# Attention row sums: pair sums added in SBUF by accumulating DMAs, one run of matmuls per block, three score banks

## What was changed

- `pair_sum` of pairs 0 and 2 stays in `pair_sum`; that of pairs 1 and 3 goes to a new tile `quad_sum` (two blocks deep). GpSimd then issues a DMA that adds `pair_sum` (1 MB) onto `quad_sum`, two per block. The last block adds nothing this way.
- TensorE has one run for the sums per block, over the two halves of `quad_sum`, in pair 3 of the next block, instead of one per pair. It writes into a bank of `scores`; ScalarE takes it out after the first exponential of that pair. `acc_sum` is gone, and its bank is the third of `scores`.
- Sums, reciprocals and the normalisation come one block later. The normalisation is behind pair 2 instead of pair 0.
- A step on TensorE is now one score tile, the transposed scores of one head, one score tile; the run with v is after step 2 in even pairs, after step 3 in odd ones. Before, a pair began with two score tiles in a row, and the run with v stood behind step 1 and the run for the sums behind step 3.
- Score tiles, maxima and splits that no block needs are left out at the end (48 of 2096 score tiles).

```diff
-        pair_sum = m.sb("pair_sum", [P, 2, 4, CH])
+        pair_sum, quad_sum = m.sb("pair_sum", [P, 2, 4, CH]), m.sb("quad_sum", [P, 2, 2, 4, CH])
...
-        scores = m.ps("scores", [P, 2, CH])
-        acc, acc_sum = m.ps("acc", [P, CH]), m.ps("acc_sum", [P, CH])
+        scores = m.ps("scores", [P, 3, CH])
+        acc = m.ps("acc", [P, CH])
...
+        place, by_dve = {}, [n + 1 for n in range(FIRST)]
+        for blk in range(BLOCKS + 1):
+            for p, n in ((p, n) for p in range(4) for n in range(8)):
+                if blk + 1 + p // 2 < BLOCKS:
+                    place[blk, "tile", p, n] = len(by_dve)
+                    by_dve.append(by_dve[-1] + 1)
+                if (p, n) == (2, 5) and blk + 1 < BLOCKS:
+                    place[blk, "maxima"] = len(by_dve)
+                    by_dve.append(by_dve[-1] + 1)
+                if (p, n) == (3, 1) and blk > 0:
+                    place[blk, "sums"] = len(by_dve)
+                    by_dve.append(by_dve[-1])
+        sums_at = {u: key[0] for key, u in place.items() if key[1] == "sums"}
...
                     for p in range(4):
-                        pair = blk * 4 + p
                         for j in (0, 2):
-                            if j == 0:
-                                pool.wait_ge(s_sum, pair + 1)
+                            if j == 0 and p % 2 == 0 and blk > 0:
+                                pool.wait_ge(s_quad[p // 2], blk * 16)
+                            if j == 0 and p % 2 == 1 and blk > 1:
+                                pool.wait_ge(s_sum, blk - 1)
                             pool.wait_ge(s_exp, blk * 16 + (p * 4 + j + 4))
-                            pool.tensor_tensor(pair_sum[:, p % 2, j:j + 2, :], probT[:, p % 2, j:j + 2, 0, :], probT[:, p % 2, j:j + 2, 1, :],
+                            out = pair_sum[:, p // 2] if p % 2 == 0 else quad_sum[:, blk % 2, p // 2]
+                            pool.tensor_tensor(out[:, j:j + 2, :], probT[:, p % 2, j:j + 2, 0, :], probT[:, p % 2, j:j + 2, 1, :],
                                                ALU.add).then_inc(s_pre, 2)
-                            if t % 2 == 1 and (p, j) in ((2, 0), (3, 2)):
+                            if t % 2 == 1 and i + 1 < TURNS and (p, j) in ((2, 0), (3, 2)):
                                 low_part(i * 2 + (2 + t // 2), 0 if p == 2 else 1)
-                        if p == 0:
+                        if p % 2 == 1 and blk + 1 < BLOCKS:
+                            pool.wait_ge(s_pre, blk * 16 + (p * 4 + 12))
+                            pool.dma_start(quad_sum[:, blk % 2, p // 2], pair_sum[:, p // 2], accum_op=ALU.add).then_inc(s_quad[p // 2], 16)
+                        if p == 2:
                             normalise(blk, t, i)
...
+                        if p == 0 and n == 6 and blk >= 2:
+                            reciprocals(blk)
...
+                            if step == 2:
+                                evacuate_pv(blk)
+                            if p == 3 and j == 0 and blk > 0:
                                 evacuate_sums(blk)
...
+            def bank_free(u):
+
+                if u - 3 in sums_at:
+                    pe.wait_ge(s_sums_out, sums_at[u - 3])
+                elif u >= 3:
+                    pe.wait_ge(s_red, by_dve[u - 3])
...
+                        for j in range(4):
+                            if needed:
+                                make_scores(place[blk, "tile", p, 2 * j], t + 1 + (p >= 2), (p + 2) % 4, 2 * j)
+                            make_scoresT(blk, t, p, j)
+                            if needed:
+                                make_scores(place[blk, "tile", p, 2 * j + 1], t + 1 + (p >= 2), (p + 2) % 4, 2 * j + 1)
+                            if p == 3 and j == 0 and blk > 0:
+                                for o in range(2):
+                                    pe.wait_ge(s_quad[o], blk * 16)
+                                sums(blk, [quad_sum[:, (blk - 1) % 2, o] for o in range(2)])
+                            if j == (2 if p % 2 == 0 else 3):
+                                if p == 1:
+                                    pe.wait_ge(s_raw, blk + 1)
+                                    if t % 2 == 0:
+                                        pe.wait_ge(s_v[t // 2], i * 16 + 16)
+                                pe.wait_ge(s_exp, blk * 16 + (p * 4 + 2))
+                                pv(v_par, last_p, 0)
+                                if p == 2 and blk + 1 < BLOCKS:
+                                    turn_maxima(place[blk, "maxima"], blk + 1)
+                                pv(v_par, last_p, 1).then_inc(s_pv, 1)
+            pe.wait_ge(s_exp, BLOCKS * 16 + 2)
             pv(1, 3, 0)
             pv(1, 3, 1).then_inc(s_pv, 1)
-            pe.wait_ge(s_pre, TURNS * NB * 16 + 8)
-            sums(3).then_inc(s_sum, 1)
+            pe.wait_ge(s_pre, BLOCKS * 16 + 8)
+            sums(BLOCKS, [pair_sum[:, 0], quad_sum[:, 1, 0], pair_sum[:, 1], quad_sum[:, 1, 1]])
```

More of the change, by code:

```diff
@@ L662, in attend @@
         QK = 3 * HD
-        AHEAD = 6
-        USES = 8 * NB + 1
-        FIRST = 8 * AHEAD + 1
+        BLOCKS = TURNS * NB
+        FIRST = 49
         ident, diag16, tri = m.sb("ident", [P, P]), m.sb("diag16", [P, P], F16), m.sb("tri", [P, P], F16)
@@ L693, in attend @@
         s_exp = m.sem("exp")
-        s_pre = m.sem("pair_sum")
+        s_pre, s_quad = m.sem("pair_sum"), m.sems("quad_sum", 2)
         s_pv, s_sum = m.sem("pv"), m.sem("sums")
         s_red = m.sem("reduced")
-        s_raw = m.sem("evacuated")
+        s_raw, s_sums_out = m.sem("pv_evacuated"), m.sem("sums_evacuated")
         s_sd, s_ss = m.sem("sums_stored"), m.sem("sums_spread")
@@ L777, in turn @@
                     blk = i * NB + t
-                    if t == 2:
+                    if t == 2 and not last:
                         wait_apart(sync, s_st, i * (16 * NB) + 32)
@@ L781, in turn @@
                         load_raw(i * 2 + 3, nxt // 2, (nxt % 2) * 2 + 1)
[L782 to L785, removed]
+                        wait_apart(sync, s_pv, blk * 4 + 2)
+                        load_v(0, nxt // 2, (nxt % 2) * 2)
+                    if not first or t >= 2:
+                        spread_sums(blk)
+                        store_recips(blk)
+                        load_recips(blk)
+                    if last and t < NB - 1:
+                        load_max_rows(blk + 1, by_dve[place[blk, "maxima"]], (t + 1) % NB // 2, (t + 1) % 2)
+                    if not last:
+                        load_max_rows(blk + 1, i * (NB * 33) + by_dve[place[t, "maxima"]], (t + 1) % NB // 2, (t + 1) % 2)
                     if t == 1 and not first:
@@ L804, in _ @@
             turn(TURNS - 1, False, True)
-            spread_sums(TURNS * NB)
-            store_recips(TURNS * NB)
-            load_recips(TURNS * NB)
+            for blk in (BLOCKS, BLOCKS + 1):
+                spread_sums(blk)
+                store_recips(blk)
+                load_recips(blk)
             store_oT(TURNS - 1, 1, TURNS * NB + 3)
-            sync.wait_ge(s_in, (2 * TURNS + 2) * 32)
+            sync.wait_ge(s_in, (2 * TURNS + 1) * 32)
             for par in range(2):
@@ L883, in _, with maxima, combine, split_max_rows @@
             dve.tensor_scalar(sc[:, 9:10], sc[:, 5:6], 1 / math.sqrt(HD), None, ALU.mult).then_inc(s_scale, 1)
-            def maxima(base, u, par, j, n):
-                dve.wait_ge(s_mx, base + (u + 1))
-                dve.tensor_reduce(half_max[:, par, j * 4 + n // 2, n % 2:n % 2 + 1], scores[:, u % 2, :], axis=AX.X, op=ALU.max,
+            def maxima(u, par, j, n):
+                dve.wait_ge(s_mx, by_dve[u])
+                dve.tensor_reduce(half_max[:, par, j * 4 + n // 2, n % 2:n % 2 + 1], scores[:, u % 3, :], axis=AX.X, op=ALU.max,
                                   negate=True).then_inc(s_red, 1)
-            def combine(base, u, par):
-                dve.wait_ge(s_red, base + (u + 2))
+            def combine(done, par):
+                dve.wait_ge(s_red, done)
                 dve.tensor_reduce(negmax[:, :], half_max[:, par, :, :], axis=AX.X, op=ALU.min).then_inc(s_cmb, 1)
[L897 to L900, removed]
+            def split_max_rows(u, batch):
+                rows = scores[0:16, u % 3, 0:P]
+                dve.wait_ge(s_mx, by_dve[u])
+                if batch > 0:
                     dve.wait_ge(s_mr, batch * 16)
                 dve.tensor_scalar(max_rows[:, 0, :], rows, 1 / MAX_ROW, None, ALU.mult).then_inc(s_mh, 1)
-                dve.wait_ge(s_mh, 1 if batch is None else batch + 1)
+                dve.wait_ge(s_mh, batch + 1)
                 dve.scalar_tensor_tensor(max_rows[:, 1, :], rows, 1 / MAX_ROW, max_rows[:, 0, :], ALU.mult, ALU.subtract).then_inc(s_red, 1)
             def reciprocals(blk):
-                dve.wait_ge(s_ss, blk * 16 + 16)
+                dve.wait_ge(s_ss, (blk - 1) * 16)
                 dve.sem_inc(s_mark, 1)
@@ L913, in _ @@
```

(111 more changed lines are left out.)

32 lines of the change are left out of this document (11 added, 21 removed).

## The computation

```python
x = x + xattn(layernorm(x), ctx, ctx)     # B=8, S=1024, D=512, 16 heads of 32
#   logits = q k^T / sqrt(32) + log(tril*1e-9 + 1e-9); attn = softmax(logits); out = attn v Wo + bo
x = x + ffn(layernorm(x))                 # D_FF=2048, weights rounded to 8 bits, activations to 16
```

## Where the time went without the edit

| | |
|---|---|
| time, median of 3 runs | 3736.55 us (3736.3 to 3737.51) |
| the profiled execution | 3737.62 us, span 3735.8 us |
| PE busy | 3519.7 us (94%) |
| DVE busy | 2543.3 us (68%) |
| ACT busy | 2123.6 us (57%) |
| POOL busy | 1659.9 us (44%) |
| granted TensorE clock, mean | 0.974 |

### One profiled run, no edit

One profiled execution on the slowest core, in us unless ns is written; L12 is line 12 of the kernel. 1 busy time (PEld: TensorE's weight loads), 2 busy tenths in 40 slices (PEclk: granted clock), 3 DMA queues, 4 the chain that ended last, 5 costly groups with the idle time before them and its releaser, 6 DMA issues. The chain is left out here.

```text
span 3735.8 us, 55200 instructions
## 1 busy us (share of the span) xinstructions
PE 3519.7 (94%) x19292; PEld 1339.5 (36%) x19292; DVE 2543.3 (68%) x4036; ACT 2123.6 (57%) x2469; POOL 1659.9 (44%) x813
## 2 busy tenths in 40 slices
PE   6999996999999999999999999996888999989999
PEld 3444441222322223222232222323443444434444
DVE  7787775777777777777777777775774444467775
ACT  3444431666666666666666666664664555465664
POOL 0000001777777777777777777776661111100000
PEclk8999996999999999999999999998998999989999
DMA  5454534122323233231322323225773454475653
GB/s 192 158 183 163 182 127 118 44 67 78 84 57 86 61 84 80 60 87 56 84 79 67 84 59 84 70 69 204 284 281 147 191 202 182 188 296 202 243 228 112
DMA packets 210974, 496.96 MB, mean 133 GB/s; under 512 B 37964, under 2 KB 71884, under 8 KB 184016
## 3 DMA queue, kind: packets, MB, share of 16 engines
q1 hardware_dynamic: 197748, 444.38, 36.1%
q10 hardware_dynamic: 13056, 50.33, 3.3%
HBM read 256.59 MB, written 186.14 MB: 119 GB/s over the span
## 5 line engine op out<-in xcount | busy, mean ns | idle before, releaser
L889 DVE TENSOR_REDUCE p_half_max<-p_scores 128x1 f32<-128x512 f32 x2096 | 1335.3, 685 | 508.4 <-PE p_scores L1005 492.9
L853 POOL TENSOR_TENSOR p_pair_sum<-p_probT 128x1024 f32<-128x1024 f32 x512 | 1203.8, 2351 | 499.7 <-ACT p_probT L977 499.6
L977 ACT ACTIVATE p_probT<-p_scoresT 128x1024 f32<-128x1024 f32 x1024 | 1008.0, 1023 | 591.7 <-PE p_scoresT L1028 299.3
L1005 PE MATMUL p_scores<-p_kq 96*128 96x512 f16 x2096 | 732.9, 390 | 68.3 <-DMA p_kq<-p_hi_lo 24.7
L1025 PE MATMUL p_scoresT<-p_kq 106*128 106x512 f16 x2048 | 642.5, 380 | 0.0
L1035 PE MATMUL p_acc<-p_probT,p_v 128*32 128x512 f32 x4112 | 507.1, 599 | 0.0
L1005 PEld LDWEIGHTS p_scores<-p_kq 96*128 96x128 f16 x2096 | 161.5, 97 | 832.9 <-DVE p_half_max L889 533.9
L1453 PE MATMUL p_acc<-p_hi,all_win 128*128 128x512 f16 x1024 | 389.7, 381 | 12.9 <-POOL p_lo L1358 12.9
L1453 PE MATMUL p_acc<-p_lo,all_win 128*128 128x512 f16 x1024 | 389.6, 380 | 0.0
L1404 DVE TENSOR_REDUCE p_high<-p_g 128x1 f32<-128x2048 f32 x64 | 146.3, 2286 | 246.6 <-ACT p_g L1435 246.6
L1435 ACT ACTIVATE p_g<-p_acc,p_b_in,p_alpha 128x512 f32<-128x512 f32 x256 | 193.6, 776 | 174.3 <-PE p_acc L1453 174.2
(11 more groups left out here) (187 smaller groups left out, 4257.3 us busy)
## 6 DMA issues: line engine op xcount, KB each, us to landing
h_s<-p_g SPq DMA_DIRECT2D x64, 1024.0 KB, 3.9
p_h<-h_s SPq DMA_DIRECT2D x64, 1024.0 KB, 8.2
p_kq<-p_hi_lo SPq DMA_DIRECT2D x396, 128.0 KB, 2.4
p_x<-x SPq DMA_DIRECT2D x33, 1024.0 KB, 8.1
p_oT<-oT_s SPq DMA_DIRECT2D x36, 512.0 KB, 4.5
p_raw<-kT_s SPq DMA_DIRECT2D x34, 512.0 KB, 4.5
p_raw<-qT_s SPq DMA_DIRECT2D x34, 512.0 KB, 5.5
p_raw<-xnT_s SPq DMA_DIRECT2D x17, 1024.0 KB, 6.8
```

What stands on the lines that cost most here:

```text
L853: pool.tensor_tensor(pair_sum[:, p % 2, j:j + 2, :], probT[:, p % 2, j:j + 2, 0, :], probT[:, p % 2, j:j + 2, 1, :], ALU.add).then_inc(s_p ...
L889: dve.tensor_reduce(half_max[:, par, j * 4 + n // 2, n % 2:n % 2 + 1], scores[:, u % 2, :], axis=AX.X, op=ALU.max, negate=True).then_inc(s ...
L977: act.activation(probT[:, p % 2, j, :, :], scoresT[:, j % 2, :, :], ACT.Exp).then_inc(s_exp, 1)
L1005: pe.matmul(scores[:, u % 2, :], kq[par][0:QK, 1, j, (t % 2 * 4 + qt) * P:(t % 2 * 4 + qt + 1) * P], kq[par][0:QK, 0, j, half * CH:(half + ...
```

## Timing with the edit

Slower: a run takes 12.5% more time than it did.

The changed kernel takes 4204.52 us (median of 4 runs, 4201.77 to 4205.96), against 3736.85 us (four runs, 3736.3 to 3737.51) before: a ratio of 1.1251, with a 95% interval of 1.1231 to 1.127. The profiled execution has a span of 4204.2 us.

What follows compares the result with a forecast made beforehand. TensorE was taken to bound the attention. From 3736.55 us, less 138 (sum runs), 58 (third bank) and 10 (score tiles left out), plus 40 (accumulating DMAs), came about 3570 us, range 3495 to 3680 in 8 cases of 10.

Steps and rivals of the forecast that it cites:

- TensorE sets the pace: In the attention, PE is busy 113.50 of 115.82 us, so work leaving its order shortens a block until another engine binds.
- One run for the sums instead of four: On TensorE, four sum runs of about 1.0 us become one of 1.85 us, saving 2.15 us per block, 138 us.
- the third bank: On TensorE, score tiles wait less for a bank's reduction: 2.3 us per block possible, about 0.9 credited, 58 us in all.
- The forecast's 28.95 us for a block: In the attention before the change, four blocks take 115.82 us, so one block takes 28.95 us.
- Each accumulating DMA has about 13 us before its buffer is wanted: Two new 1 MB DMAs per block, each with about two pairs, 13 us, before its buffer is wanted.
- The way to a slower kernel: DMAs landing after 13 us or costing GpSimd over 4 us each delay exponentials' buffers: about 3800 us; slower has chance 0.12.
- The charge of 0.6 us per block: For GpSimd issuing the accumulating DMAs and their traffic against small transfers of maxima: 0.6 us per block, 40 us added.
- The clock was taken as full: In the attention, engine busy times were taken at full clock, with 28.95 us per block.

## Afterwards

### Why the prediction was wrong

The forecast was about 3570 us (3495 to 3680), faster with a chance of 0.85; the kernel took 4204.5 us.

Main cause of the 468 us: in every second block VectorE stops for about 21 us before it can take a reciprocal, 33 times and 685.2 us in all (8.4 us before), and its in-order queue holds the maxima, and through them TensorE, ScalarE and GpSimd. The change asks for the row sums in pair 0 of a block instead of pair 3, 10.8 us after ScalarE has taken them out instead of 16.2 us. SyncE sends them as before behind twelve loads of `kq` (the tile with the keys and queries of coming blocks, 128 KB each) and three loads of 512 KB. With the two sum transfers moved ahead of those loads that wait fell to 42.5 us; with no accumulating DMA at all but the old order it still was 536.5 us, in a kernel of 4041 us.

Second cause, hidden behind the first: accumulating DMAs that run beside the `kq` loads. With the sums moved ahead alone the kernel took 3989 us, because half of these DMAs then ran beside the loads and TensorE waited 440.8 us for `kq` parts. With that half, 63 DMAs, left out too (the sums are then incomplete) it took 3612.5 us, and the wait was 90.0 us. In the changed kernel itself only one in four ran beside the loads, and they account for 4.5 of the 20.8 us of each stall (16.3 us with none of them). Each edit alone left the kernel slower than the one before; the two together made it faster, with incomplete sums.

Point by point:

- **The step that failed.** The forecast took the work off TensorE's order, checked the new buffers against the new DMAs, and had no term at all for VectorE's wait for the sums. It put at nothing, without a reason, that the diff moves `reciprocals` to pair 0. That wait measured 685.2 us. Three parts of the kernel meet in it: the place of VectorE's wait, SyncE's order of issue, and the loads that come once in two blocks. The forecast had no row of SyncE's queue; in the trace of the kernel before, that queue issues the spread of the sums 15.6 us after the loads begin (1538.50 to 1554.13), where asking in pair 3 came late enough to hide it.
- TensorE sets the pace, the forecast said, so what leaves its order shortens a block. This holds for a block in which nothing waits, and fails for the kernel. PE's busy time fell by 141.5 us; its idle time rose by 609.9 us.
- One run for the sums instead of four, 138 us less, and the third bank, 58 us less: right for a block that nothing disturbs. The run takes 1.85 us as forecast. Without the accumulating DMAs and with the sums moved ahead, two starts of the eviction of `pv_out`, one such block apart, are 26.0 us apart (1508.35 and 1534.33). Before, such starts were 29.4 and 29.1 us apart. (The forecast's 28.95 us for a block comes from a window that ends early: the same instruction stands at 1499.58 and, four blocks later, at 1616.64, which is 29.3 us per block.) That is 3.3 us less, of which 2.15 us is the sum runs, and the 1.1 us that are left fit the 0.9 us credited to the bank, though no run tests the bank alone. But only every second block was so. From the first to the last of eight periods of two blocks the average was 27.7 us per block, against 29.4 before, so even that kernel realised about half of the gain: it took 3611.6 us, where the forecast's terms without the 40 us for the DMAs give 3530.
- Each accumulating DMA has about 13 us before its buffer is wanted: right and beside the point. The DMAs landed in a median of 7.3 us, and the view of waits has no line of an engine waiting for them. The way to a slower kernel was sought there, and in GpSimd's time to issue one (feared above 4 us, 0.87 us measured). That route would have given 3800 us, and it was not taken; that the kernel became slower does not confirm it.
- The charge of 0.6 us per block, 40 us in all, for issuing these DMAs and for their traffic against the small transfers of maxima: this term was mis-sized too, and named the wrong victim. With the sums moved ahead the DMAs cost 377 us, nearly all at the places where they meet the `kq` loads; the 63 elsewhere cost 0.9 us, which is nothing that one run can show. The twelve `kq` loads took 7.8 to 9.1 us to issue before, about 12.8 us in the changed kernel with one of these DMAs beside them, and 12.8 to 17.6 us with two.
- The clock was taken as full. Behind the stall that was followed, TensorE ran 5.84 us at 0.51 of its clock; over 300 us of the attention the mean was 0.84. An estimate for two blocks: a stall of 20.8 us, plus 2.9 us for those 5.84 us at half rate, less 2 x 3.3 us of work saved, is 17.1 us; measured were 75.0 us from one set of `kq` loads to the next, against 58.8 before, so 16.2 us.

Not settled: no run shows a kernel that computes all the sums and is faster than before. The runs leave out DMAs, they do not move them. Even without them TensorE still waits about 90 us for the `kq` parts, against 24.7 us in the kernel before; that the shorter block gives the same loads less time would explain it, and is not tested. Why the `kq` loads take longer to issue beside GpSimd's DMAs is not shown either.

### What to carry to other kernels

When a change moves a wait to an earlier place on an in-order engine, follow the awaited data back through the queue that sends it: here 8 KB stood behind 12.8 us of issuing and 3 MB of loads once in two blocks. Price a new DMA not by its own deadline but by what shares the DMA engines with it at that moment; the same DMA cost nothing that could be seen away from the `kq` loads and about 6 us beside them (377 us over 63, with the sums moved ahead). Where two waits end nearly together, removing either shows less than its share (215 and 163 us here, 593 us for both), so try both edits together before judging one.

### What the runs showed of the hardware

- An accumulating DMA of 1 MB within SBUF landed in 7.1 to 8.4 us (medians), a plain copy of the same size from the same queue in 4.9 us. In the same two kernels a `kq` load of 128 KB landed in 6.4 us (8.4 us for the addition) and 3.5 us, and in 2.4 us without either. So the adding itself slows the transfer and the loads beside it. Issuing kept GpSimd for 0.87 us with the adding and 0.58 us without.
- DMAs issued by GpSimd slow the issuing on SyncE: in the attention (1400 to 1900 us) twelve 128 KB DMAs took 7.8 to 9.1 us to issue with none beside them, 9.6 to 10.7 us beside plain copies, and 12.8 to 17.6 us beside two additions. The Trainium skill, "DMA: Bandwidth & Descriptors", "Issuing engines are not separate DMA queues", says that DMAs of all engines run on the same 16 DMA engines and interleave; that a `kq` load from SyncE lands in 6.4 us instead of 2.4 us when GpSimd's additions run agrees with it. It also calls the time to issue usually small beside the DMA; here one issue took 0.65 us (7.8 us over 12) where one DMA landed in 2.4 us, so issuing was not small.
- A stall of 21 us costs more than itself: the 5.84 us behind it ran at a granted clock of 0.51, and the 5.23 us behind one of 14.2 us at 0.50.
